# Query matrix first, pieces behind the context, and wider VectorE instructions in an eight-core transformer layer

## The chip, the cores and the metric

The kernel runs on the eight cores of one Trainium2 chip, each with its own eighth of the batch (8 of 64 sequences) and no exchange between them. The metric is device time in microseconds of the slowest core. TensorE is PE in the profile, VectorE DVE, ScalarE ACT, GpSimd POOL, SyncE SP; a weight load of TensorE is PEld.

## The reference, cut to what matters

```python
def layer(x, ctx):                      # x (64, 32, 512), ctx (64, 257, 512)
    t = layernorm(x); Q = t @ Wq.T + bq; K = ctx @ Wk.T + bk
    x = x + softmax(Q @ K.T / sqrt(512)) @ ctx
    h = layernorm(x)
    q, k, v = (h @ ((qw - 8) * scales_by_group_of_128)).split_heads   # 32, 8 and 8 heads of 128
    q, k = rope(q), rope(k)             # x*cos + rotate_half(x)*sin
    x = x + causal_softmax(q @ k.T / sqrt(128)) @ v, heads joined, @ dequantised(qw_o)
    y = layernorm(x)
    return x + mx(silu(mx(y) @ mx4(w_gate).T) * (mx(y) @ mx4(w_up).T)) @ mx4(w_down).T
    # mx, mx4: rounded to 6 and 4 bits with one shared exponent for a block of 32
```

## The kernel before, in words

A core has 256 tokens (two halves of 128) and runs through five stages. What one engine does is a list in program order; engines meet at semaphores, and each stands at its next wait until it is met.

**Head.** `ln_stats` and `ln_apply` normalise X on DVE, PE turns it, ACT copies it out (line 1030). PE forms Q with WqT (line 418, ACT adds the bias at 1039), then Q·Wk, "K'" (line 426, copied out at 1044), the bias scores (431), the scores against the turned context (`scores_x`, line 440, keys_in), and the weighted sums of the context (`attend`, line 462, one group of eight matmuls for each half T and each 128 keys h, each behind its own semaphore ctx_in[T][h]). DVE does `softmax_x`, `finish_x` and `residual_x`; then X is normalised again, turned (`turn_x1`, with `stay_busy` matmuls of line 472 between) and split in a high half (ACT, line 1058) and a low half (`x1_low`, line 787). SP issues all loads of this stage in one order on one queue: x, consts, the two scale tables, feed-forward chunks 0 and 1, WqT, the biases, Wk, chunks 2 and 3, eight ctx_t, the last context row, eight ctx. POOL issues the integer weight "pieces": 0 and 1 as soon as ctx_in[1][0] is full (line 1196), 2 when chunk 4 has landed, 3 when chunk 5 has.

**Projections.** 24 units of 256 output columns go through PE (`project`, line 499) in 27 staggered steps, four groups of 128 inputs each; behind each group ACT rescales the bank by a ratio of scales (`scale_bank`, line 1072), and behind the last one copies it out (`unit_out`, line 1087). DVE turns each integer piece into f16 (`zero_point`, line 754) before PE reads it, and forms the rotary products (`rope_products`, line 859): for each of 20 units, one instruction with the cosines and one with the sines. Between them stand the scores of four pairs of key heads (`scores`, `softmax_1`, `softmax_2`, `context`).

**Feed-forward weights.** They are rounded to 4 bits beside all this. ACT takes absolute values (`ff_sizes`, line 1025) at fixed steps: chunk 4 behind step 1, chunk 5 behind step 2. Chunk c is loaded by SP only when its buffer is free; chunks 4 and 5 only behind piece_in[0], that is when piece 0 has landed. DVE works on pairs of chunks: `ff_masked`, then `ff_maxima`, which halves the blocks of 32 by pairwise maxima (line 681, then 690 four times), then `ff_floor`, `ff_rounded`, `ff_capped`, `ff_last`. `FF_PART_STEP` and `FF_PART_HEAD` say by hand behind which step these parts stand; ff_step counts them, 15 for a pair of chunks.

**Heads.** `output(h)` (line 576) for 32 heads, rescaled by ACT (line 1132) or, for the heads that are not in SCALAR_HEADS, half by DVE (`scale_output`, line 927), with the last scores and the feed-forward rounding still beside it.

**Feed-forward.** Third normalisation, quantised X, gate and up (608), their product, quantised, down (633), out.

Of the kernel before, what the change touches and what calls it, by code (L numbers as in the profile page):

```python
# [27 lines left out]
P = 128  # L28
S = 32
# [22 lines left out]
FF_STEPS = 15  # L52
# [26 lines left out]
def const_table():  # L79
# [8 lines left out]
    return np.concatenate([np.cos(freqs), np.sin(freqs), -np.sin(freqs), causal, *own, np.full((P, 1), -0.5), np.eye(P)], 1).astype(np.float32)  # L88


def build(nc, x, ctx, ctx_t, wq_t, bq, wk, bk, pieces, s_qkv, s_o, ff, consts, out):
# [9 lines left out]
    with es:  # L101
# [47 lines left out]
        cosT, sinT = CT[:, 0:S].unsqueeze(1).to_broadcast([P, 2, S]), CT[:, S:3 * S].rearrange("p (h i) -> p h i", h=2)  # L149
        causal = CT[:, 3 * S:5 * S].bitcast(BF16)  # L150
        own = CT[:, 5 * S:5 * S + NT * B].rearrange("p (t b) -> p t b", t=NT)
        mhalf = CT[:, 5 * S + NT * B:5 * S + NT * B + 1]
        ident = CT[:, 5 * S + NT * B + 1:5 * S + NT * B + 1 + P]
# [191 lines left out]
        def _(sp):  # L345
            def load_ff(c):
                if c >= FF_SLOTS:
                    sp.wait_ge(ff_step, FF_STEPS * ((c - FF_SLOTS) // 2) + 12 + c % 2)
                sp.dma_start(FA[:, c % FF_SLOTS], ff[:, FF_CHUNK * c:FF_CHUNK * (c + 1)]).then_inc(ff_in[c % FF_SLOTS], 16)  # L349
# [13 lines left out]
            sp.dma_start(CT[:], consts).then_inc(consts_in, 16)  # L363
            sp.dma_start(SQ[:], s_qkv).then_inc(scales_in, 16)
# [3 lines left out]
            sp.dma_start(WqT, wq_t.rearrange("(k p) d -> p k d", p=P)).then_inc(wq_in, 16)  # L368
            sp.dma_start(bqS, bq).then_inc(bias_in, 16)
            sp.dma_start(bkS, bk).then_inc(bias_in, 16)  # L370
            sp.dma_start(Wk, wk.rearrange("(k p) d -> p k d", p=P)).then_inc(wk_in, 16)
            load_ff(2)
            load_ff(3)
            for b in range(QB):
                load_keys(b)
# [26 lines left out]
        def _(pe):  # L402
# [80 lines left out]
            stay_busy(2, 10)  # L483
# [171 lines left out]
        def _(v):  # L655
# [653 lines left out]
```

## Time and profile before

| what | us |
|---|---|
| three runs | 236.92, 239.04, 239.58 |
| median | 239.04 |
| the profiled execution, slowest core (5), first to last instruction | 236.9 |
| its other cores | 228.0 to 235.4 |
| DVE busy on core 5 | 190.5 |
| ACT busy on core 5 | 157.3 |

No second time is given for the profiled execution: its span on the slowest core agrees with the lowest of the three runs. Loads of one kind, from the page's list of DMA issues: x 512 KB, consts 152.5, scale tables 96 and 64, feed-forward chunks 704 each, WqT and Wk 1024 each, ctx_t 514 each, ctx 512 each, pieces 512 each as stored (they are read as four-byte integers, so 1024 from memory).

A group's "mean ns" is one instruction's own duration; neighbours overlap by some 0.08 us, so that a pair is shorter than two means. A timeline row with x8 is a merged run of eight instructions. "<-" names what ended the idle time in front of it.

### The profile page before, as it was taken

The page shows a single profiled execution, that of the slowest core. Times are in us where ns is not written, and L with a number is a line of the kernel's source. Part 1 is how long each engine was busy: PE and PEld are TensorE (multiplying, and loading weights), DVE is VectorE, ACT ScalarE, POOL GpSimd, SP SyncE. Part 2 cuts the span into 40 slices and gives each one's busy share as a digit, 9 for nine tenths or more (in the row PEclk, how much of TensorE's full clock was granted, in tenths as well). Part 3 has the DMA queues.
Part 4 walks back from the last instruction along what each step waited for, and adds up shares of the span by engine and source line. Part 5 has one row for each costly group of instructions (what it writes and reads, how often), then busy time and mean ns, then how long its engine had stood idle before and what let it go on. Part 6 is the DMA issues. An engine that isn't in the chain of part 4 may idle for free.

```text
span 236.9 us, 4321 instructions; the slowest of 8 cores (228.0 to 236.9 us)
## 1 busy us (share of the span) xinstructions
PE 192.3 (81%) x1667; PEld 122.0 (52%) x1667; DVE 190.5 (80%) x315; ACT 157.3 (66%) x375; POOL 26.3 (11%) x41
## 2 busy tenths in 40 slices
PE   0329899899668678987997978789989899999954
PEld 0218686315334455644675655467846577644421
DVE  0899981657649999999999987896699595698992
ACT  2231511302799998999879999884999499854321
POOL 0200000030110000000000112000000000021770
PEclk9999886877888888888688888686888589999999
DMA  5989999997599988199525876990999309000002
GB/s 147 268 298 297 345 326 328 332 192 158 165 166 216 194 176 235 27 201 214 89 35 89 145 104 121 138 176 6 167 203 174 69 0 125 0 1 3 0 0 89
DMA packets 27587, 35.62 MB, mean 150 GB/s; under 512 B 18472, under 2 KB 18856, under 8 KB 27568
## 3 DMA queue, kind: packets, MB, share of 16 engines
q1 hardware_dynamic: 24688, 24.87, 39.7%
q0 software_dynamic: 2880, 10.49, 27.3%
q8 instruction: 13, 0.21, 0.3%
q14 instruction: 6, 0.05, 0.1%
HBM read 40.99 MB, written 0.52 MB: 175 GB/s over the span
## 4 chain that ended last, share of the span: by engine, by line
PE 30%; ACT 28%; SPq 15%; DVE 14%; DMA 6%; issue 4%; POOL 1%; POOLq 1%; ACTq 0%; DVEq 0%
ACT ps L1072 16%; PE ps L576 8%; SPq L359 7%; PE ps L499 6%; DMA region<-ctx 6%; PE ps L472 5%; PE ps L527 4%; ACT region L1087 4%; ACT FT L1025 4%; SPq L361 3%; SPq L349 2%; PE ps L541 2%; ACT ps L1132 2%; DVE region L900 2%; DVE region L957 1%
## 5 line engine op out<-in xcount | busy, mean ns | idle before, releaser
L499 PE MATMUL ps<-lnT,WR 128*128 128x256 f16 x384 | 62.0, 308 | 16.2 <-ACT ps L1072 14.5
L1072 ACT ACTIVATE ps<-ps,RQ 128x256 f32<-128x256 f32 x144 | 59.8, 615 | 6.5 <-PE ps L499 6.5
L499 PEld LDWEIGHTS ps<-lnT,WR 128*128 128x128 f16 x384 | 35.5, 106 | 41.2 <-ACT ps L1072 31.6
L1132 ACT ACTIVATE ps<-ps,RO 128x256 f32<-128x256 f32 x98 | 37.3, 511 | 5.4 <-PE ps L576 5.1
L576 PE MATMUL ps<-region,WR 128*128 128x256 f16 x256 | 37.6, 306 | 2.8 <-DVE ps L927 1.5
L576 PEld LDWEIGHTS ps<-region,WR 128*128 128x128 f16 x256 | 25.8, 107 | 13.2 <-issue 5.4
L1191 POOL DMA_DIRECT2D WR<-pieces x20 | 11.5, 577 | 124.9 <-PE ps L499 78.9
L1087 ACT ACTIVATE region<-ps,SQ 128x256 f32<-128x256 f32 x48 | 24.4, 654 | 1.1 <-PE ps L499 1.1
L859 DVE TENSOR_TENSOR region<-region,CT 128x512 f32<-128x512 f32 x32 | 20.5, 682 | 1.5 <-ACT region L1087 1.4
L717 DVE TENSOR_TENSOR FI<-FA,FI 128x1408 f16<-128x1408 f32 x12 | 19.1, 1616 | 0.0
L1025 ACT ACTIVATE FT<-FA 128x1408 bf16<-128x1408 bf16 x12 | 18.0, 1500 | 0.5 <-DMA FA<-ff 0.5
L900 DVE TENSOR_TENSOR region<-ps,region 128x512 f16<-128x512 f32 x16 | 10.2, 681 | 5.5 <-ACT region L1103 5.4
L418 PE MATMUL ps<-region,WR 128*128 128x256 f32 x32 | 9.4, 466 | 5.8 <-DMA WR<-wq_t 5.8
L754 DVE TENSOR_SCALAR WR<-WR 128x2048 f16<-128x2048 bf16 x20 | 13.7, 684 | 0.0
L541 PE MATMUL ps<-region 32*128 32x128 f32 x128 | 11.6, 331 | 1.2 <-DVE region L900 1.2
L527 PE MATMUL ps<-region 64*32 64x128 f32 x512 | 11.9, 335 | 0.0
L541 PEld LDWEIGHTS ps<-region 32*128 32x128 f32 x128 | 9.8, 230 | 3.6 <-issue 3.6
L472 PE MATMUL ps<-FM 128*128 128x512 bf16 x45 | 11.5, 409 | 0.0
L418 PEld LDWEIGHTS ps<-region,WR 128*128 128x128 f32 x32 | 7.6, 241 | 7.6 <-DMA WR<-wq_t 6.2
L406 PE MATMUL ps<-CT,XN 128*128 128x128 f32 x16 | 3.8, 400 | 8.7 <-DVE XN L668 8.7
L1103 ACT ACTIVATE region<-ps 128x512 f16<-128x512 f32 x16 | 9.1, 652 | 2.4 <-PE ps L541 2.4
L608 PE MATMUL ps<-region 128*128 128x512 bf16 (+1 forms) x48 | 10.1, 357 | 0.7 <-DVE region L979 0.5
(118 smaller groups left out, 267.3 us busy)
## 6 DMA issues: line engine op xcount, KB each, us to landing
WR<-pieces POOLq DMA_DIRECT2D x20, 512.0 KB, 6.9
FA<-ff SPq DMA_DIRECT2D x12, 704.0 KB, 9.1
region<-ctx_t SPq DMA_DIRECT2D x8, 514.0 KB, 17.1
region<-ctx SPq DMA_DIRECT2D x8, 512.0 KB, 14.8
WR<-wq_t SPq DMA_DIRECT2D x1, 1024.0 KB, 12.8
WR<-wk SPq DMA_DIRECT2D x1, 1024.0 KB, 15.0
X<-x SPq DMA_DIRECT2D x1, 512.0 KB, 5.2
out<-region SPq DMA_DIRECT2D x2, 256.0 KB, 2.1
```

The source lines that it names most:

```text
L418: mm = pe.matmul(ps[:, m // 2, m % 2 * TOK:(m % 2 + 1) * TOK], WqT[:, k, m * P:(m + 1) * P], xnT[:, k], start=(k == 0), stop=(k == KC - 1))
L472: pe.matmul(ps[:, bank], FM[:, 0, 0:P], FM[:, 0, P:P + 512], start=True, stop=True)
L499: mm = pe.matmul(ps[:, PROJECT_BANK[b], m * TOK:(m + 1) * TOK], w, lnT[:, z, g], start=(g == 0 and m == 0 and z == 0), stop=(z == 1), skip ...
L527: mm = pe.matmul(ps[S * j:S * (j + 1), 3 + kv, q * P:(q + 1) * P], KR[at, z, b * S:(b + 1) * S], QR[at, p % 2, o, h, b * P:(b + 1) * P], s ...
L541: mm = pe.matmul(context_bank(j)[:, kv * REP:(kv + 1) * REP, q], V[at, p % 3, kv, q], PT[at, p % 2, kv, q], start=True, stop=True, tile_po ...
L576: mm = pe.matmul(ps[:, bank, n % 2 * TOK:(n % 2 + 1) * TOK], w, CX[:, z, h], start=(h < 2 and n % 2 == 0 and z == 0), stop=(z == 1), skip_ ...
L717: v.tensor_tensor(FI[:].bitcast(F16)[:, at_k], FA[:, (2 * c + k) % FF_SLOTS], FI[:, at_k], ALU.mult).then_inc(ff_step, 1)
L859: ins = v.tensor_tensor(dst, src, t.unsqueeze(2).to_broadcast([P, 2, B, S]), ALU.mult)
L1025: act.activation(FT[:, c % 2 * FF_CHUNK:(c % 2 + 1) * FF_CHUNK], FA[:, c % FF_SLOTS].bitcast(BF16).rearrange("p (n h) -> p n h", h=2)[:, : ...
L1072: ins = act.activation(at, at, ACT.Identity, scale=RQ[:, g, 2 * u + m:2 * u + m + 1])
L1087: ins = act.activation(dst[:, m], ps[:, PROJECT_BANK[b], m * TOK:(m + 1) * TOK], ACT.Identity, scale=SQ[:, KC - 1, 2 * u + m:2 * u + m + 1])
L1132: ins = act.activation(at, at, ACT.Identity, scale=RO[:, h, n:n + 1])
```

## The change

The loads of SP are put in another order: WqT and the biases stand behind consts, ahead of the scale tables and chunks 0 and 1; ctx_t 0 to 3 stand ahead of chunks 2 and 3. POOL waits for ctx_in[1][1] in place of ctx_in[1][0] ahead of pieces 0 and 1. PE's loops of K' have the input group k outside and wait for one group at a time, and so does `scores_x`. ACT sizes chunk 1 in place of chunk 2 between the bias additions, chunk 2 behind them. Of the first `stay_busy` two matmuls go. On DVE `ff_capped(1)` moves ahead of `residual_x(1)`, and `ff_last(1)` ahead of `zero_point(1)`. The two rotary products become one instruction over a table that holds the cosines twice (16 KB more in consts), the two score turns of `softmax_1` one, and the last three of the four halvings of `ff_maxima` one tensor_reduce; the step count falls from 15 to 13.

```diff
@@ -85,7 +85,7 @@
     own = [np.arange(8)[None, :] == 4 * T + np.arange(P)[:, None] // S for T in range(2)]
-    return np.concatenate([np.cos(freqs), np.sin(freqs), -np.sin(freqs), causal, *own, np.full((P, 1), -0.5), np.eye(P)], 1).astype(np.float32)
+    return np.concatenate([np.cos(freqs), np.cos(freqs), np.sin(freqs), -np.sin(freqs), causal, *own, np.full((P, 1), -0.5), np.eye(P)], 1).astype(np.float32)
@@ -146,11 +146,11 @@
-        cosT, sinT = CT[:, 0:S].unsqueeze(1).to_broadcast([P, 2, S]), CT[:, S:3 * S].rearrange("p (h i) -> p h i", h=2)
-        causal = CT[:, 3 * S:5 * S].bitcast(BF16)
-        own = CT[:, 5 * S:5 * S + NT * B].rearrange("p (t b) -> p t b", t=NT)
-        mhalf = CT[:, 5 * S + NT * B:5 * S + NT * B + 1]
-        ident = CT[:, 5 * S + NT * B + 1:5 * S + NT * B + 1 + P]
+        turns = CT[:, 0:4 * S].rearrange("p (o h i) -> p o h i", o=2, h=2)
+        causal = CT[:, 4 * S:6 * S].bitcast(BF16)
+        own = CT[:, 6 * S:6 * S + NT * B].rearrange("p (t b) -> p t b", t=NT)
+        mhalf = CT[:, 6 * S + NT * B:6 * S + NT * B + 1]
+        ident = CT[:, 6 * S + NT * B + 1:6 * S + NT * B + 1 + P]
@@ -345,7 +345,7 @@
                 if c >= FF_SLOTS:
-                    sp.wait_ge(ff_step, FF_STEPS * ((c - FF_SLOTS) // 2) + 12 + c % 2)
+                    sp.wait_ge(ff_step, FF_STEPS * ((c - FF_SLOTS) // 2) + 10 + c % 2)
                 sp.dma_start(FA[:, c % FF_SLOTS], ff[:, FF_CHUNK * c:FF_CHUNK * (c + 1)]).then_inc(ff_in[c % FF_SLOTS], 16)
@@ -361,18 +361,18 @@
             sp.dma_start(CT[:], consts).then_inc(consts_in, 16)
+            sp.dma_start(WqT, wq_t.rearrange("(k p) d -> p k d", p=P)).then_inc(wq_in, 16)
+            sp.dma_start(bqS, bq).then_inc(bias_in, 16)
+            sp.dma_start(bkS, bk).then_inc(bias_in, 16)
             sp.dma_start(SQ[:], s_qkv).then_inc(scales_in, 16)
             load_ff(1)
-            sp.dma_start(WqT, wq_t.rearrange("(k p) d -> p k d", p=P)).then_inc(wq_in, 16)
-            sp.dma_start(bqS, bq).then_inc(bias_in, 16)
-            sp.dma_start(bkS, bk).then_inc(bias_in, 16)
             sp.dma_start(Wk, wk.rearrange("(k p) d -> p k d", p=P)).then_inc(wk_in, 16)
+            for b in range(QB):
+                load_keys(b)
             load_ff(2)
             load_ff(3)
-            for b in range(QB):
-                load_keys(b)
             for b in range(QB, B):
@@ -420,12 +420,13 @@
             pe.wait_ge(bias_in, 32)
-            pe.wait_ge(qt_ready, KC)
-            for m in range(KC):
-                for k in range(KC):
+            for k in range(KC):
+                pe.wait_ge(qt_ready, k + 1)
+                for m in range(KC):
                     mm = pe.matmul(ps[:, 2 + m // 2, m % 2 * TOK:(m % 2 + 1) * TOK], Wk[:, k, m * P:(m + 1) * P], QT[:, k],
-                                   start=(k == 0), stop=(k == KC - 1))
-                mm.then_inc(qp_done, 1)
+                                   start=(k == 0 and m % 2 == 0), stop=(k == KC - 1), skip_group_check=True)
+                    if k == KC - 1 and m % 2 == 1:
+                        mm.then_inc(qp_done, 1)
             for T in range(NT):
@@ -434,8 +435,8 @@
                 pe.wait_ge(keys_in[T], 16 * QB)
-                pe.wait_ge(qp_ready, KC)
                 for k in range(KC):
+                    pe.wait_ge(qp_ready, k + 1)
                     for j in range(QB):
@@ -480,7 +481,7 @@
             turn_x1(0)
-            stay_busy(2, 10)
+            stay_busy(2, 8)
             turn_x1(1)
@@ -683,18 +684,19 @@
                 at, fi, half = FF_STEPS * c, FI[:, 0:FF_PAIR // 2], MX // 2
-                for k in range(2, 6):
-                    half //= 2
-                    v.wait_ge(ff_step, at + k)
-                    to = famax.unsqueeze(2) if half == 1 else elements(fi, MX // 2, 0, half)
-                    v.tensor_tensor(to, elements(fi, MX // 2, 0, half), elements(fi, MX // 2, half, half), ALU.max).then_inc(ff_step, 1)
+                half //= 2
+                v.wait_ge(ff_step, at + 2)
+                v.tensor_tensor(elements(fi, MX // 2, 0, half), elements(fi, MX // 2, 0, half), elements(fi, MX // 2, half, half),
+                                ALU.max).then_inc(ff_step, 1)
+                v.wait_ge(ff_step, at + 3)
+                v.tensor_reduce(famax, elements(fi, MX // 2, 0, half), AX.X, ALU.max).then_inc(ff_step, 1)
                 top, cap, least = (t.bitcast(U16) for t in (famax, fcap, fleast))
-                v.wait_ge(ff_step, at + 6)
+                v.wait_ge(ff_step, at + 4)
                 v.tensor_scalar(top, top, float(FF_ONE), None, ALU.subtract).then_inc(ff_step, 1)
-                v.wait_ge(ff_step, at + 7)
+                v.wait_ge(ff_step, at + 5)
                 v.tensor_scalar(cap, top.unsqueeze(2).to_broadcast([P, FF_BLOCKS, 2]), EXPBITS >> 16, 0x40, ALU.bitwise_and,
                                 ALU.bitwise_or).then_inc(ff_step, 1)
-                v.wait_ge(ff_step, at + 8)
+                v.wait_ge(ff_step, at + 6)
                 v.tensor_scalar(least, cap, float(0x40 + (2 << 7)), None, ALU.subtract).then_inc(ff_step, 1)
@@ -825,14 +827,14 @@
             ln_apply(2, 0, x1n_ready)
+            ff_capped(1)
             residual_x(1)
             x1_low(1)
-            ff_capped(1)
+            ff_last(1)
             zero_point(1)
-            ff_last(1)
@@ -850,14 +852,12 @@
                     wait(v, s_done, NT * (p - 1))
-                src = TB[:, m % 3].rearrange("p h (b i) -> p h b i", i=S)
-                for o, t in enumerate((cosT, sinT)):
-                    if what == "k":
-                        dst = U[:, o].rearrange("p h (b i) -> p h b i", i=S)
-                    else:
-                        dst = QR[:, p % 2, o].rearrange("p h (b r i) -> p h b r i", b=B, r=REP)[:, :, :, r]
-                    ins = v.tensor_tensor(dst, src, t.unsqueeze(2).to_broadcast([P, 2, B, S]), ALU.mult)
-                ins.then_inc(rope_mul, 1)
+                src = TB[:, m % 3].rearrange("p h (b i) -> p h b i", i=S).unsqueeze(1).to_broadcast([P, 2, 2, B, S])
+                if what == "k":
+                    dst = U.rearrange("p o h (b i) -> p o h b i", i=S)
+                else:
+                    dst = QR[:, p % 2].rearrange("p o h (b r i) -> p o h b r i", b=B, r=REP)[:, :, :, :, r]
+                v.tensor_tensor(dst, src, turns.unsqueeze(3).to_broadcast([P, 2, 2, B, S]), ALU.mult).then_inc(rope_mul, 1)
@@ -874,9 +874,7 @@
                 n = 6 * p
-                for kv in range(2):
-                    ins = v.transpose(S2[:, kv * NT * P:(kv + 1) * NT * P], ps[:, 3 + kv, 0:NT * P])
-                ins.then_inc(s_step, 1)
+                v.transpose(S2.rearrange("p (k c) -> p k c", k=2), ps[:, 3:5, 0:NT * P]).then_inc(s_step, 1)
                 v.wait_ge(s_step, n + 1)
@@ -1030,17 +1028,17 @@
             ff_sizes(0)
-            ff_sizes(1)
             act.wait_ge(bias_in, 32)
                 if m == 2:
-                    ff_sizes(2)
+                    ff_sizes(1)
                 act.wait_ge(qt_done, m // 2 * 2 + 2)
                                bias=bqS[:, m:m + 1]).then_inc(qt_ready, 1)
+            ff_sizes(2)
             ff_sizes(3)
             for m in range(KC):
-                act.wait_ge(qp_done, m // 2 * 2 + 2)
+                act.wait_ge(qp_done, m // 2 + 1)
                 act.activation(QP[:, m], ps[:, 2 + m // 2, m % 2 * TOK:(m % 2 + 1) * TOK], ACT.Copy).then_inc(qp_ready, 1)
@@ -1193,7 +1191,7 @@
             root(1)
-            po.wait_ge(ctx_in[1][0], 32)
+            po.wait_ge(ctx_in[1][1], 32)
             load_piece(0)
```

## Rows read from the trace of the kernel before

**Rows 1.** The page: GB/s moved by the DMA engines in 40 slices of 5.92 us.
```profile
GB/s 147 268 298 297 345 326 328 332 192 158 165 166 216 194 176 235 27 201 214 89 35 89 145 104 121 138 176 6 167 203 174 69 0 125 0 1 3 0 0 89
```

**Rows 2.** All cores: span and mean granted TensorE clock.
```profile
core 2: 234.2 us, clock 0.845
```

**Rows 3.** Timeline, core 5, 0 to 66 us: start, us, engine line op [idle before <-releaser].
```profile
16.47 9.41 PE L418 MATMUL ps<-region,WR 128*128 128x256 f32 x32 [5.77 <-DMA WR<-wq_t]
...
26.91 8.66 PE L426 MATMUL ps<-region,WR 128*128 128x256 f32 x32 [1.02 <-ACT region L1039]
...
37.51 5.74 PE L440 MATMUL ps<-region 128*32 128x257 f32 x64
...
40.95 0.48 DVE L767 TENSOR_SCALAR region<-ps,small 128x257 f32<-128x257 f32 x1 [3.17 <-PE ps L440]
...
47.53 1.29 POOL L1191 DMA_DIRECT2D WR<-pieces  x2 [38.58 <-DMA region<-ctx]
...
49.73 1.26 PE L462 MATMUL ps<-region 128*32 128x512 f32 x8
...
51.17 0.55 DVE L668 TENSOR_SCALAR XN<-X,small 128x512 f32<-128x512 f32 x1 [0.68 <-POOL small L1187]
...
51.54 1.83 PE L462 MATMUL ps<-region 128*32 128x512 f32 x8 [0.55 <-DMA region<-ctx]
...
54.21 3.17 PE L472 MATMUL ps<-FM 128*128 128x512 bf16 x10
...
55.26 0.90 SPq L349 DMA_DIRECT2D FA<-ff  x2
...
59.37 0.69 PE L499 MATMUL ps<-lnT,WR 128*128 128x256 f16 x4
...
62.25 0.58 POOL L1191 DMA_DIRECT2D WR<-pieces  x1 [6.31 <-DMA FA<-ff]
...
63.20 1.39 ACT L1025 ACTIVATE FT<-FA 128x1408 bf16<-128x1408 bf16 x1
```

**Rows 4.** One line's DMAs: pieces on core 5, issue to landing.
```profile
DMA to landing us min/median/max: 5.7/6.9/12.0
```

**Rows 5.** Timeline of ACT, the sizing of chunk 4: core 0, then core 2.
```profile
62.56 1.38 ACT L1025 ACTIVATE FT<-FA 128x1408 bf16<-128x1408 bf16 x1 [0.85 <-DMA FA<-ff]
...
60.83 1.39 ACT L1025 ACTIVATE FT<-FA 128x1408 bf16<-128x1408 bf16 x1
```

**Rows 6.** Timeline of ACT, the last key-softmax exponential: core 5, then core 2.
```profile
152.41 0.63 ACT L1098 ACTIVATE region<-region 128x512 f32<-128x512 f32 x1
...
149.71 0.63 ACT L1098 ACTIVATE region<-region 128x512 f32<-128x512 f32 x1
```

**Rows 7.** Waits of ACT, core 5, 66 to 152 us: in total, times, longest; the whole answer.
```profile
ACT ps L1072 <- PE ps L499: 4.1, 6, 0.9
ACT region L1087 <- PE ps L499: 1.1, 1, 1.1
```

**Rows 8.** Groups by form, core 5: busy us, mean ns of one.
```profile
L859 DVE TENSOR_TENSOR region<-region,CT 128x512 f32<-128x512 f32 x32 | 20.5, 682 | 1.5 <-ACT region L1087 1.4
...
L878 DVE STREAM_TRANSPOSE region<-ps 128x256 f32<-128x256 f32 x8 | 3.1, 424 | 1.8 <-PE ps L527 1.8
...
L957 DVE TENSOR_REDUCE region<-region 128x16 f32<-128x512 f32 x4 | 2.7, 686 | 0.1
...
L957 DVE TENSOR_REDUCE region<-region 128x11 f32<-128x352 f32 x2 | 1.0, 520 | 0.1
```

**Rows 9.** Timeline, core 5: the two rotary products of one tile.
```profile
81.56 1.28 DVE L859 TENSOR_TENSOR region<-region,CT 128x512 f32<-128x512 f32 x2
```

**Rows 10.** Chain of waits, core 5, 152 to 206 us: start, us, what.
```profile
175.32 0.42 DVE FI L690
...
176.84 0.20 DVE small L693
...
184.70 1.78 PE ps L576 x8
```

More of the change, by code:

```diff
@@ L51 @@
 FF_ONE = 0x13
-FF_STEPS = 15
+FF_STEPS = 13
 UNIT8 = 16.0
@@ L708, in ff_floor @@
                 at = FF_STEPS * c
-                v.wait_ge(ff_step, at + 9)
+                v.wait_ge(ff_step, at + 7)
                 v.tensor_tensor(by_block(FM[:, c]), by_block(FM[:, c]), of_block(fleast), ALU.max).then_inc(ff_step, 1)
-                v.wait_ge(ff_step, at + 10)
+                v.wait_ge(ff_step, at + 8)
                 v.tensor_scalar(FI[:].bitcast(U16), FM[:, c].bitcast(U16), -1.0, float(254 << 7), ALU.mult, ALU.add).then_inc(ff_step, 1)
             def ff_rounded_chunk(c, k):
-                v.wait_ge(ff_step, FF_STEPS * c + 11)
+                v.wait_ge(ff_step, FF_STEPS * c + 9)
                 at_k = slice(k * FF_CHUNK, (k + 1) * FF_CHUNK)
@@ L728, in ff_last @@
             def ff_last(c):
-                v.wait_ge(ff_step, FF_STEPS * c + 14)
+                v.wait_ge(ff_step, FF_STEPS * c + 12)
                 v.tensor_tensor(FM[:, c], FM[:, c], FI[:].bitcast(F16), ALU.mult).then_inc(ff_step, 1)
```

## The prediction

> **What bounds the kernel now.** I read the page's rate of the DMA engines first, then the timeline of the head, then ACT's waits, then the chain of waits, and last the groups by form. Differences are worked out on core 5, the slowest of the profiled execution, and checked on core 2.
>
> The head is bound by bytes. All that stands before the last context row block is x, consts, scale tables, four chunks, two matrices, eight ctx_t and eight ctx: 14.2 MB by the list of loads. The slices of 5.92 us sum to 13.9 MB at 47.4 us [rows 1], so the queue never rests, and PE waits for the last ctx until 51.54 [rows 3]. But PE is not far behind: it could have taken that group at 49.73 + 1.26 = 50.99 [rows 3]. Byte bound and PE bound are a tie, so only both together give something.
>
> The projections are bound by ACT. Between 66 and 152 us ACT idles 5.2 us in all, and only for PE, never for DVE [rows 7]. From the sizing of chunk 4 to the exponential that ends the stage is 152.41 - 63.20 = 89.2 us on core 5 and 149.71 - 60.83 = 88.9 on core 2 [rows 3, 5, 6]: a constant, though the one started 2.4 us later. What counts of the head is therefore when ACT gets past that sizing, not when the first matmul runs. On core 0 that sizing already waits 0.85 us for its chunk [rows 5].
>
> From 171 to 185 us the chain runs over DVE, and PE waits for it at 184.70 [rows 10].
>
> **The change part by part: query matrix first.** WqT had two chunks and the scale tables ahead, 1.6 MB, 5.4 us at 298 GB/s [rows 1]. Q so starts at 11.1 in place of 16.47 and ends at 20.5, by 9.41 us [rows 3]. Wk has the same bytes ahead as before; 4.4 MB were moved at 18.4 us, and what is moved is full some 2 to 2.6 us later (the last ctx: 14.2 MB moved at 48.5, had pieces not come in, full at 51.5), so Wk is there at 21.0. K' runs from 21.1 to 29.8 (8.66 us), where it ran from 26.91. Group by group waiting removes the wait for all four bias additions, which is hidden behind Wk now. Bias scores end at 32.0.
>
> Here the 5.4 us are mostly given back. Chunk 3 now has ctx_t 0 to 3 ahead of it: 8.0 MB, moved at 29.5, full at about 31.7. ACT stands there ahead of copying K' out (it must size chunks 2 and 3 first), so K' is out from 33.3 on. `scores_x(0)` runs near 33.6 to 36.5, and `scores_x(1)` needs ctx_t 4 to 7, 10.0 MB, moved at 35.8, full near 38.2: later than PE would want them, 0.7 us after 37.51, where the first scores began before [rows 3]. DVE gets chunk 3 at 33.3, needs 6.5 us for `ff_scales(1)` and `ff_floor(1)`, and reaches the first softmax at 39.8, against 40.95 [rows 3]. With the same distance from there, PE is ready for the last `attend` group at 50.99 - 1.15 = 49.8. The scale tables come some 3 us later; `ratios` moves, and nothing waits for it before the projections.
>
> **Pieces behind the context.** POOL issued pieces 0 and 1 at 47.53, 4 us ahead of the last ctx landing at 51.54 [rows 3], and each is read as 1 MB. Without them the last 0.4 MB after 47.4 us take 1.2 us, and with 1.6 to 2.6 us until full that is 50.2 to 51.2; I take 50.3. The last group ends at 51.6 (53.37 before). `ff_capped(1)`, 1.62 us put ahead of `residual_x(1)`, stands behind an `ln_apply(2)` that ended at 51.72, 10.8 us behind the first softmax [rows 3]; by the same distance it ends at 39.8 + 10.8 + 1.6 = 52.2, so 0.6 of that is lost to DVE. From the end of the group to the first projection were 59.37 - 53.37 = 6.0 us. Ten busy matmuls are 3.17 us [rows 3], two are 0.6; I take 0.4 as gain (0 to 0.6). First projection: 57.7, by this path.
>
> What is late next is the piece itself. Issued at 50.3 it needs 5.7 us at best on this core, 6.9 in the median [rows 4]; it took 55.26 - 47.53 = 7.7 with context beside it [rows 3]. I take 5.7, since the queue is empty: 56.0. `zero_point(0)` and `x1_low(1)` behind it, 0.7 each, allow the first projection at 57.4. SP is behind that landing too: chunks 4 and 5 are issued on piece_in[0], so at 56.0 and not 55.26, and POOL's pieces 2 and 3 behind the chunks. Chunk 4 took 62.25 - 55.26 = 7.0 at most, POOL's own start included [rows 3]; I take 6.7. It lands at 62.7. ACT would be there at 57.7 + 63.20 - 59.37 = 61.5 and waits 1.2 us. The sizing starts at 62.7 in place of 63.20: **0.5 us gained** on core 5, with all other engines' earlier work turned into waiting. Bounds: piece in 5.0 us, no wait, 1.7 gained; 7.7 us, sizing at 64.7, 1.5 lost. Core 2, at 60.83 before, comes to 62.7 as well: 234.2 + 1.9 = 236.1 [rows 2], still below core 5's 236.4.
>
> The Trainium skill, page "DMA: Bandwidth & Descriptors", section "Anatomy of one DMA", has a fixed 2.0 us and the bytes at 436 GB/s; for a piece that would be 4.4 us as an estimate, and chunk 4 would land ahead of ACT: the second rival below. No row here is that short; the trace so far is against it.
>
> **Wider instructions.** Two rotary products last 1.28 us [rows 9], one is 0.682 for 512 elements; the two reductions of 512 and 352 differ by 0.166 us, 1.04 ns an element [rows 8]. One of 1024 is 0.682 + 0.53 = 1.215: 0.07 saved, 20 times, 1.3 us. A score turn of 512 costs 0.424 + 0.27 = 0.69 in place of some 0.77: 0.08, four times. The four halvings take 176.84 - 175.32 = 1.52 us [rows 10]; the first, 0.44, stays, a reduction of 704 elements is 0.686 + 0.20 = 0.89: 0.19 saved, six times, 1.1 us. If it read 16-bit data at twice that rate, 0.55 would be saved. Nothing in the rows speaks for an added cost by the number of groups: 16 groups and 11 have the same fixed part of 0.15 [rows 8]; for 88 none is shown. No gain is the other bound of all three.
>
> The Trainium skill, "VectorE: DVE Perf Modes", "The perf-mode tier table", says that tensor_reduce has only the mode of one element a cycle, for bf16 too, while tensor_tensor reaches two. By it the reduction is 0.89, by a doubled rate 0.52 and 2.2 us less in sum; the sum above goes by the rows.
>
> So DVE has 2.7 us less. Beside the projections ACT covers it: ACT waits never for DVE [rows 7]. On the path lie the last products (0.1), the last turn (0.1) and one `ff_maxima` (0.2); for the places where PE waits for a `zero_point` I add 0.15. **0.55 us gained.**
>
> Sum: 0.5 + 0.55 = 1.05 from 236.9 in the profiled execution. That one agrees with the lowest of three runs; carried to the median, 239.04, I forecast 238.0.
>
> **The rivals.** 1. *Late pieces, slower.* POOL's new wait lets the queue run dry, piece 0 takes 7.7 us as now, chunk 4 lands at 64.7 and ACT starts its 89 us then: 1.5 lost, 0.55 gained, 240.0. It decides from a landing of piece 0 more than 6.8 us after its issue (50.3 + 6.8 + 6.7 = 63.8, less the 0.55). For it speaks the median of 6.9 [rows 4], against it that those shared the engines with chunks. 2. *The whole head.* Piece 0 in 5 us or less: ACT doesn't wait, 1.7 + 0.55, 236.8. 3. *Widths reach the path.* DVE is busy nearly throughout; if its lateness delays PE, and by it ACT, in ways that the waits hide, another 1.7 us come: 236.3. Against it: the two rows of ACT's waits. With rival 2 it makes 235.1. 4. *The widths do nothing*: four-dimensional patterns or 88 short groups cost what the fewer instructions save; 238.6.
>
> **How the numbers follow.** Forecast 0.45 (own range 237.2 to 239.2), rival 1 0.17, rival 2 0.17, rival 3 alone 0.08 and with 2 0.06, rival 4 0.07. The runs of before spread by 2.7 us, and about 1% is what a measurement of this kernel can tell from no change: 236.65 and 241.4. Faster by more holds rival 3 in both forms, less than half of rival 2 and an edge of the forecast, 0.26; slower by more needs rival 1 with a late core, 0.08; between them 0.66. The range, from rivals 2 with 3 to rival 1: 235.3 to 240.4.
>
> **What would show it.** Q near 11 us, K' near 21, first scores delayed to 33 or later, the last ctx near 50.3, piece 0 within 6 us of its issue, first projection near 57.6, ACT's sizing of chunk 4 ended by a DMA near 62.7 on most cores; from there 89 us to the last exponential, as before. DVE instructions of 1.2 us (rotary), 0.7 (turn), 0.9 (reduction). It is wrong if ACT doesn't wait for chunk 4, if the 89 us shrink, or if piece 0 takes over 7 us.

## The result, and the profile after

The changed kernel takes 239.95 us (median of 20, 238.85 to 242.51), the kernel before 238.57 beside it (median of 20, 236.50 to 241.41). The ratio is 1.0071, 95% interval 1.0048 to 1.0095: slower by 0.7%, where 0.4% faster was forecast. The profiled execution spans 233.3 to 239.3 us by core, 239.3 on core 7. Its own time, 241.07, lies 1.8 us above that span, as it does in every run here (1.8 in the mean), so the 236.9 of the kernel before stands for some 238.7 us, not for the lowest of the runs. Ratios, spans and counts leave out disturbed executions (one half of the chip over 1% longer than the other at a lower granted clock, or over 1.5% above the fastest of the kernel), while medians and the profiled executions of e1 and e3 below do not.

Timeline of the head after, core 7, the slowest, first what came as forecast (rows of before: [rows 3]):

```profile
11.35 9.78 PE L418 MATMUL ps<-region,WR 128*128 128x256 f32 x32 [2.40 <-DMA WR<-wq_t]
20.97 7.07 PE L426 MATMUL ps<-region,WR 128*128 128x256 f32 x32
33.57 3.65 PE L441 MATMUL ps<-region 128*32 128x257 f32 x32 [3.85 <-ACT region L1042]
38.06 1.95 PE L441 MATMUL ps<-region 128*32 128x257 f32 x32 [0.83 <-DMA region<-ctx_t]
39.80 0.49 DVE L769 TENSOR_SCALAR region<-ps,small 128x257 f32<-128x257 f32 x1
```

The whole matrix stage is 5 to 6 us earlier, and by the first softmax, 39.80 for 40.95, all but 1.2 us is given back, at the two waits that were named: PE for ACT, which sizes chunks 2 and 3 ahead of copying K' out, then for ctx_t. The same core from the last context on:

```profile
51.48 1.07 PE L463 MATMUL ps<-region 128*32 128x512 f32 x8 [1.28 <-DMA region<-ctx]
51.73 1.29 POOL L1189 DMA_DIRECT2D WR<-pieces  x2 [44.54 <-DMA region<-ctx]
53.04 0.56 POOL L1185 TENSOR_TENSOR small<-small,CT 128x1 f32<-128x1 f32 x1
53.64 0.55 DVE L669 TENSOR_SCALAR XN<-X,small 128x512 f32<-128x512 f32 x1 [3.53 <-POOL small L1185]
54.10 1.62 DVE L728 TENSOR_TENSOR FM<-FM,small 128x2816 bf16<-128x2816 bf16 x1
55.64 0.75 DVE L783 SCALAR_TENSOR_TENSOR X<-ps,small,X 128x512 f32<-128x512 f32 x1
59.20 0.82 SPq L349 DMA_DIRECT2D FA<-ff  x2
59.21 0.69 DVE L756 TENSOR_SCALAR WR<-WR 128x2048 f16<-128x2048 bf16 x1 [0.48 <-DMA WR<-pieces]
60.90 0.60 PE L500 MATMUL ps<-lnT,WR 128*128 128x256 f16 x4 [0.16 <-issue]
65.34 1.38 ACT L1023 ACTIVATE FT<-FA 128x1408 bf16<-128x1408 bf16 x1 [0.70 <-DMA FA<-ff]
65.61 0.58 POOL L1189 DMA_DIRECT2D WR<-pieces  x1 [7.46 <-DMA FA<-ff]
```

The row at 53.64 is the one to see: DVE idles 3.53 us for a value of one column that POOL makes in 0.56 us (`root(2)`, row 53.04). POOL's statistics were ready long before; POOL stood at its wait for the last context (44.54 us idle in the row at 51.73) and then issued two pieces. Behind it `ln_apply(2)`, `ff_capped(1)` and `residual_x(1)` are late, the last at 55.64. Before, core 5, it came at 53.43, and `ln_apply(2)` waited for POOL 0.68 us [rows 3]:

```profile
53.43 0.75 DVE L781 SCALAR_TENSOR_TENSOR X<-ps,small,X 128x512 f32<-128x512 f32 x1 [1.71 <-PE ps L462]
```

The chain of waits names the other half, on the same core (start, us, what):

```profile
38.25 13.19 DMA region<-ctx
...
51.73 7.45 DMA WR<-pieces
...
59.20 6.12 DMA FA<-ff
...
65.61 7.45 DMA WR<-pieces
```

Behind the context three transfers hang on one another, piece, chunk, piece, and the chain runs through them with no engine's work between. Before, core 5, it ran from the last context on over PE and ACT. ACT's waits after, core 7, 66 to 157 us, against [rows 7]:

```profile
ACT ps L1070 <- PE ps L500: 4.1, 5, 2.8
ACT FT L1023 <- DMA FA<-ff: 2.7, 3, 1.5
ACT region L1085 <- PE ps L500: 0.7, 1, 0.7
```

There is now a wait for chunks, 2.7 us (0.70 of it ahead of chunk 4 itself), which core 5 of the kernel before has not at all. Four of the eight cores have such waits after, 0.7 to 2.7 us. And the queue runs dry. Windows of 2 us, core 7 after, then core 5 before; the last two columns are the DMA engines' busy share and GB/s:

```profile
46.00:48.00 2.00, 2.00 (x16) 0.39 (x8) 0.94 (x1) 0.00 (x0) 0.00 (x0) 0.65 1.01 313
48.00:50.00 2.00, 2.00 (x14) 0.45 (x10) 1.67 (x4) 0.00 (x0) 0.00 (x0) 1.00 0.45 164
50.00:52.00 2.00, 0.72 (x12) 0.16 (x8) 0.11 (x1) 0.00 (x0) 0.27 (x1) 1.00 0.10 40
52.00:54.00 2.00, 0.55 (x8) 0.00 (x0) 0.36 (x1) 0.00 (x0) 1.59 (x3) 1.00 0.09 12
```
```profile
48.00:50.00 2.00, 2.00 (x12) 0.50 (x10) 1.90 (x3) 0.00 (x0) 0.81 (x2) 0.81 0.75 156
50.00:52.00 2.00, 1.45 (x12) 0.16 (x8) 0.96 (x4) 0.00 (x0) 0.56 (x1) 0.78 1.04 202
52.00:54.00 2.00, 2.00 (x12) 0.70 (x5) 0.57 (x1) 0.00 (x0) 0.00 (x0) 0.50 1.14 178
```

Groups by form, DVE, after: the wider instructions (busy us, mean ns of one).

```profile
L860 DVE TENSOR_TENSOR region<-region,CT 128x1024 f32<-128x1024 f32 x16 | 19.4, 1219 | 2.6 <-ACT region L1085 2.5
L692 DVE TENSOR_REDUCE small<-FI 128x88 bf16<-128x704 bf16 x6 | 5.3, 886 | 0.2
L877 DVE STREAM_TRANSPOSE region<-ps 128x512 f32<-128x512 f32 x4 | 2.9, 713 | 2.5 <-PE ps L528 2.5
```

1219, 886 and 713 ns, forecast as 1215, 890 and 690. DVE's busy time falls from 190.5 us (core 5 before) to 188.5 (core 7 after), where 2.7 less was forecast.

### The profile page after: what moved, and what is told of

Same layout as the page of the kernel before. It is cut to its first block, busy times and chain, and to the rows that moved or that the text cites. A ratio compares the mean times of both kernels' runs of the same rounds, so it can differ in the third digit from the quotient of the medians.

```text
span 239.3 us, 4281 instructions; the slowest of 8 cores (233.3 to 239.3 us)
## 1 busy us (share of the span) xinstructions
PE 178.9 (75%) x1665; PEld 114.3 (48%) x1665; DVE 188.5 (79%) x279; ACT 156.8 (66%) x375; POOL 26.5 (11%) x41
## 4 chain that ended last, share of the span: by engine, by line
DVE 37%; PE 15%; SPq 15%; DMA 14%; ACT 10%; issue 5%; POOL 1%; POOLq 1%; DVEq 0%; ACTq 0%
SPq L359 7%; DMA WR<-pieces 6%; PE ps L577 6%; DVE region L860 6%; DMA region<-ctx 6%; DVE FI L719 4%; ACT ps L1070 4%; SPq L361 3%; DVE WR L756 3%; PE ps L473 3%; DMA FA<-ff 3%; DVE region L898 2%; SPq L349 2%; DVE FM L712 2%; PE ps L528 2%
## 5 line engine op out<-in xcount | busy, mean ns | idle before, releaser
L500 PE MATMUL ps<-lnT,WR 128*128 128x256 f16 x384 | 58.3, 292 | 22.9 <-ACT ps L1070 18.4
L1070 ACT ACTIVATE ps<-ps,RQ 128x256 f32<-128x256 f32 x144 | 58.3, 562 | 6.4 <-PE ps L500 6.3
L577 PE MATMUL ps<-region,WR 128*128 128x256 f16 x256 | 33.5, 277 | 5.1 <-ACT ps L1130 2.9
L577 PEld LDWEIGHTS ps<-region,WR 128*128 128x128 f16 x256 | 23.2, 99 | 14.3 <-issue 8.1
L1023 ACT ACTIVATE FT<-FA 128x1408 bf16<-128x1408 bf16 x12 | 17.2, 1436 | 16.7 <-DMA FA<-ff 16.7
L1085 ACT ACTIVATE region<-ps,SQ 128x256 f32<-128x256 f32 x48 | 22.9, 595 | 0.7 <-PE ps L500 0.7
L860 DVE TENSOR_TENSOR region<-region,CT 128x1024 f32<-128x1024 f32 x16 | 19.4, 1219 | 2.6 <-ACT region L1085 2.5
L679 DVE TENSOR_SCALAR FM<-FT 128x2816 uint16<-128x2816 uint16 x6 | 5.3, 891 | 8.8 <-ACT FT L1023 8.8
L542 PE MATMUL ps<-region 32*128 32x128 f32 x128 | 9.8, 293 | 3.2 <-DVE region L898 3.2
L528 PE MATMUL ps<-region 64*32 64x128 f32 x512 | 11.1, 294 | 0.7 <-issue 0.7
L473 PE MATMUL ps<-FM 128*128 128x512 bf16 x43 | 11.1, 412 | 0.0
L542 PEld LDWEIGHTS ps<-region 32*128 32x128 f32 x128 | 8.2, 194 | 5.2 <-issue 5.2
```

The costliest lines, as they stand in the source:

```text
L473: pe.matmul(ps[:, bank], FM[:, 0, 0:P], FM[:, 0, P:P + 512], start=True, stop=True)
L500: mm = pe.matmul(ps[:, PROJECT_BANK[b], m * TOK:(m + 1) * TOK], w, lnT[:, z, g], start=(g == 0 and m == 0 and z == 0), stop=(z == 1), skip ...
L542: mm = pe.matmul(context_bank(j)[:, kv * REP:(kv + 1) * REP, q], V[at, p % 3, kv, q], PT[at, p % 2, kv, q], start=True, stop=True, tile_po ...
L577: mm = pe.matmul(ps[:, bank, n % 2 * TOK:(n % 2 + 1) * TOK], w, CX[:, z, h], start=(h < 2 and n % 2 == 0 and z == 0), stop=(z == 1), skip_ ...
L860: v.tensor_tensor(dst, src, turns.unsqueeze(3).to_broadcast([P, 2, 2, B, S]), ALU.mult).then_inc(rope_mul, 1)
L1023: act.activation(FT[:, c % 2 * FF_CHUNK:(c % 2 + 1) * FF_CHUNK], FA[:, c % FF_SLOTS].bitcast(BF16).rearrange("p (n h) -> p n h", h=2)[:, : ...
```

## The experiments

Working theory: the time went to the moved issue of pieces, by what it holds back, and the head's reordering and the widths are harmless. Rivals: the reordering of the head itself, or the widths, cost time.

One table holds all. Ratios are against the kernel before on the same chip: e1 to e4 ran on one, e5 to e8 on a second, e9 to e12 on a third, where the kernel before has medians of 238.62, 238.16 and 237.50. "Span" is the mean span of the cores with a mean granted clock of 0.88 or more, over the executions that the ratio counts (standard error 0.1 to 0.25, 0.4 for e2); for the kernel before it is 232.6 on each of the three chips of the experiments. The changed kernel was measured apart from them, beside its own 20 runs of the kernel before. "Low" counts the others (for the kernel before on the three chips together; its median is that beside the changed kernel). The stage columns are means of eight cores in the profiled execution: last ctx landed, piece 0 issued and landed, `ln_apply(2)`, first projection, chunk 4 landed, its sizing on ACT. The columns of one kernel differ by core by 1 to 3 us, so differences of some tenths say little. All are worked out from the runs' times and traces; "late" and "early" say which ctx semaphore POOL waits for.

```
                        median  ratio [95%]             span   low     ctx  issue piece0 ln(2)  proj chunk4 sizing
before                  238.57  1                       232.6  60/448  50.5  47.8  54.4  50.4  57.9  61.0  61.9
after (late)            239.95  1.0071 [1.0048, 1.0095] 235.7  0/152   51.2  51.5  58.0  53.4  61.1  64.6  65.2
e1_head_only            239.70  1.0052 [1.0007, 1.0096] 234.6  0/80    50.9  51.2  57.4  53.3  60.7  63.7  64.7
e2_widths_only          238.32  0.9960 [0.9925, 0.9996] 231.9  22/56   50.5  47.8  54.6  49.7  58.5  60.7  62.3
e3_root2_first          238.35  1.0033 [0.9985, 1.0080] 233.9  0/88    50.4  51.0  57.2  50.9  59.0  63.6  63.6
e4_pieces_early         235.79  0.9888 [0.9834, 0.9942] 232.2  0/48    50.6  48.3  54.8  51.0  58.4  61.1  62.3
e5_order_only (early)   236.99  0.9963 [0.9926, 1.0000] 232.5  0/80    50.6  48.0  55.3  50.8  58.3  61.3  62.3
e6_late_pieces_only     240.89  1.0106 [1.0058, 1.0153] 234.7  8/48    51.2  51.5  57.9  53.4  60.8  64.4  65.0
e7_wq_first_only        236.92  1.0006 [0.9962, 1.0049] 232.1  2/88    50.9  48.4  54.7  50.3  58.6  60.8  62.3
e8_chunks_free          238.35  1.0035 [0.9992, 1.0077] 234.5  0/88    50.8  51.1  58.4  53.0  60.4  53.0  64.3
e9_root2_chunks_free    238.91  1.0052 [1.0006, 1.0098] 233.5  0/72    50.9  51.3  58.4  50.3  59.8  53.1  63.8
e10_early_again         236.20  0.9942 [0.9909, 0.9976] 232.3  0/88    50.6  48.0  55.2  50.9  58.5  61.2  62.4
e11_widths_wq_first     235.79  0.9908 [0.9872, 0.9944] 231.6  0/80    50.8  48.3  55.1  50.2  58.4  61.4  62.0
e12_early_capped_late   235.97  0.9938 [0.9905, 0.9972] 232.1  0/88    50.6  48.2  54.9  51.2  57.7  61.4  62.0
```

**Which half: e1 and e2.** e1 is the changed kernel with the old, narrower DVE instructions; e2 the kernel before with the wider ones.

> The new head alone, the old VectorE instructions. Theory A (the head costs, the widths give): slower than the kernel before by 1.2% (0.8 to 1.6), since ScalarE's sizing of chunk 4 stands near 65 us as in the changed kernel (62 before) and no narrower VectorE work gives 1 to 2 us back. Rival B (the widths cost, by their patterns, and the head is neutral): within 0.3% of before.

> The wider instructions alone, the old head. Theory A: 0.2 to 0.8% faster than before (0.5 us by the path worked out, up to 2 us if VectorE's lateness matters beside the projections). Rival B: slower by 0.4 to 1%.

The head alone is slower, 1.0052, the widths alone faster by 0.4%, 0.1 to 1.8 us by the interval; forecast were 0.55. So the loss is in the head. e1 and e5 (below) differ by POOL's semaphore alone: 1.0052 with late pieces, 0.9963 with early ones.

**The moved issue alone: e6.**

```
-            po.wait_ge(ctx_in[1][0], 32)
+            po.wait_ge(ctx_in[1][1], 32)
```

> The kernel before with POOL waiting for ctx_in[1][1] in place of ctx_in[1][0], nothing else. Theory D+C (a piece issued 3 us later brings chunk 4 and ScalarE's sizing some 3 us later, and root(2) behind it the first projection): sizing of chunk 4 near 65 us, slower by 1.0 to 1.8%. If the late pieces cost only together with the new order: within 0.5% of before.

One changed semaphore in the kernel before costs 1.1%, and its stage columns are those of the changed kernel: piece 0 at 57.9, sizing at 65.0.

**Back again: e4, and e10, the same kernel on another chip.** The changed kernel with `ctx_in[1][0]`.

> The changed kernel with POOL waiting for ctx_in[1][0] again: pieces 0 and 1 are issued near 47.5 us. Theory D: sizing of chunk 4 back near 62 us and 1.0 to 1.5% faster than the changed kernel, 0.3 to 0.8% faster than before. If the other parts of the head (order of loads, ScalarE's and VectorE's order) cost, it stays slower than before by over 0.3%.

> The same kernel as e4: the changed kernel with the pieces issued as before the change. If e4 (ratio 0.9888, 6 runs) was the kernel and not the chip, it is 236 to 237 again, ratio 0.988 to 0.993, and beats e11 and the kernel before. If e4 was luck, it is 238 and e5 (0.9963) is the better guide.

0.9888 and 0.9942: faster than both kernels, the intervals of the two touch. With e6 and e1 that makes three pairs of kernels in which one semaphore index costs about 1% or more; that the late issue is the cause of the loss is shown. Timeline of e10, core 7, to be laid beside the same core of after:

```profile
47.96 1.29 POOL L1189 DMA_DIRECT2D WR<-pieces  x2 [40.36 <-DMA region<-ctx]
49.79 0.56 POOL L1185 TENSOR_TENSOR small<-small,CT 128x1 f32<-128x1 f32 x1 [0.54 <-DVE small L664]
50.39 0.55 DVE L669 TENSOR_SCALAR XN<-X,small 128x512 f32<-128x512 f32 x1 [0.68 <-POOL small L1185]
50.85 1.62 DVE L728 TENSOR_TENSOR FM<-FM,small 128x2816 bf16<-128x2816 bf16 x1
52.38 0.74 DVE L783 SCALAR_TENSOR_TENSOR X<-ps,small,X 128x512 f32<-128x512 f32 x1
55.58 0.82 SPq L349 DMA_DIRECT2D FA<-ff  x2
62.14 1.38 ACT L1023 ACTIVATE FT<-FA 128x1408 bf16<-128x1408 bf16 x1 [0.74 <-DMA FA<-ff]
```

POOL has the pieces out before DVE's statistics are there, so `root(2)` waits for DVE and not DVE for POOL, 0.68 us for 3.53. The last context isn't later for it (50.6 us).

**What the late issue holds back: e3, e8, e9.** e3 moves `root(2)` ahead of POOL's new wait, e8 takes the wait for piece_in[0] ahead of chunks 4 and 5 from SP, e9 does both.

```
+            root(2)
             po.wait_ge(ctx_in[1][1], 32)
             load_piece(0)
             load_piece(1)
-            root(2)
```
```
-            sp.wait_ge(piece_in[0], 16)
```

> The changed kernel with POOL's root(2) ahead of its wait for the last context block. Theory C (the x chain is late because root(2) stands behind the pieces on POOL): ln_apply(2) near 50.5 us in place of 53 to 54, residual_x(1) right behind the last attend group, first projection 2 to 3 us earlier. Theory D (the landing of piece 0 and of chunk 4 behind it sets the start of the projections' steady part): ScalarE's sizing of chunk 4 stays at 64 to 66 us, and the time moves by less than 0.3% although the first projection is earlier.

> The changed kernel with chunks 4 and 5 issued right behind the context, without SP's wait for piece 0. Theory D (ScalarE waits for chunk 4): the sizing of chunk 4 comes at the end of step 1, near 64 us, with no wait for a DMA; but piece 0 shares the engines with the chunks and lands later than 58 us, so that the first projection is later (61.5 to 63). Faster than the changed kernel by under 0.5%, or slower.

> The changed kernel with late pieces, but root(2) ahead of POOL's wait and chunks 4 and 5 not behind piece 0. The third part of the new wait is then the landing of piece 0 itself, which the first projection needs. If the three are all of the price, the first projection stays near 59 (58.98 in e3, where piece 0 landed at 57.2 and zero_point(0) followed), against 58.4 with early pieces, and the time is 0.6 us over that of e10: some 237. If late pieces cost by something else as well (DMA engines that are shared longer), the time stays at 238.3, as e3 and e8.

Where two kernels differ by the late issue alone, it costs 2.1 us of span (before 232.6 and e6 234.7 on one chip; e5 232.5 and e1 234.6 on two). The changed kernel's own 235.7 stands 1 us above e6 and e1, whose stage columns are nearly its own, and it was measured apart, so the 3.4 from it to e10 may hold a part of the chip's own. With `root(2)` freed, 1.7 of span are left over early pieces (e3 and e4, same chip), with the chunks freed 2.2 (e8 over e10), with both 1.2 (e9 and e10, same chip). By the one base or the other `root(2)` alone is worth 0.4 to 1.8 us and the chunks' wait nothing to 1.2, each with a standard error of some 0.25, and the ratios don't separate them: those of e3, e8 and e9 have intervals that overlap each other and that of after's. What is shown of `root(2)` is the stages: `ln_apply(2)` 53.4 and 50.9, first projection 61.1 and 59.0; the sizing then starts with the landing of chunk 4 on seven of eight cores (four of eight in after). e3's piece 0 goes out 0.5 us earlier than after's in the mean, so even there part of the difference isn't `root(2)`.

e9 missed the first branch of its expectation: the first projection is at 59.8, not 59, and the time 1.1% above that of e10 by the ratios (1.0052 and 0.9942), not 0.6 us. That leans to its second branch, that late pieces cost by something else as well; piece 0 lands no earlier than in after (58.4). Timeline of e9, core 4:

```profile
49.65 0.55 POOL L1184 TENSOR_TENSOR small<-small,CT 128x1 f32<-128x1 f32 x1 [41.45 <-DVE small L663]
51.25 1.29 POOL L1188 DMA_DIRECT2D WR<-pieces  x2 [1.05 <-DMA region<-ctx]
54.72 1.27 POOL L1188 DMA_DIRECT2D WR<-pieces  x2
58.65 0.69 DVE L755 TENSOR_SCALAR WR<-WR 128x2048 f16<-128x2048 bf16 x1 [3.31 <-DMA WR<-pieces]
60.04 0.60 PE L499 MATMUL ps<-lnT,WR 128*128 128x256 f16 x4 [2.70 <-DVE lnT L788]
64.25 1.38 ACT L1022 ACTIVATE FT<-FA 128x1408 bf16<-128x1408 bf16 x1
```

`root(2)` is out at 49.65, and DVE now stands 3.31 us for the piece, with `x1_low(1)` (L788) queued behind that `zero_point(0)`; PE waits 2.70 for it. With the chunks free, POOL also issues pieces 2 and 3 at 54.72, beside piece 0 on its way, which takes 7.2 us in the mean for 6.5 in after. SP's old wait may have been keeping the engines clear for piece 0. That this contention makes the 0.7 us is argued, not shown.

**The parts of the new order: e5, e7, e11, e12.** e5 is the new order with early pieces and the old widths. e7 is the kernel before with only these lines ahead of the scale tables:

```
+            sp.dma_start(WqT, wq_t.rearrange("(k p) d -> p k d", p=P)).then_inc(wq_in, 16)
+            sp.dma_start(bqS, bq).then_inc(bias_in, 16)
+            sp.dma_start(bkS, bk).then_inc(bias_in, 16)
             sp.dma_start(SQ[:], s_qkv).then_inc(scales_in, 16)
```

e11 is e7 with the wider instructions; e12 is e10 with `ff_capped(1)` back behind `x1_low(1)` and `ff_last(1)` back behind `zero_point(1)`.

> The new head with pieces 0 and 1 at their old place, and the old VectorE instructions: the order of loads and of ScalarE's, TensorE's and VectorE's work alone. Theory E (the new order keeps the granted TensorE clock of the cores above 0.88, where a quarter of the cores run at 0.80 to 0.85 with the old head, and those are the slowest): no core below 0.88, 0.5 to 0.9% faster than before. Rival F (the 1.1% of the kernel with early pieces comes from the widths): within 0.3% of before.

> The kernel before with WqT and the two biases ahead of the scale tables and chunks 0 and 1 in SP's order, nothing else. Theory E, if it is the early start of Q (and the rest of TensorE behind it) that keeps the clock: few or no cores below 0.88 and 0.3 to 0.9% faster than before. If the clock hangs on the pause ahead of the first scores, which this order does not make, a quarter of the cores stay below 0.88 and the time stays within 0.3%.

> The kernel before with the wider instructions and the query matrix moved ahead, nothing else of the new head. e7 showed WqT first alone to end the low clock (4 of 96 cores), with the same median, and the widths alone gave 0.9960. If the rest of the new order (keys ahead of chunks 2 and 3, waits by group, ff_capped(1) earlier) gives nothing, this is level with e10: 236.5, ratio 0.991. If that rest is worth the difference of e5 and e7, it is 0.4% better or worse than e10.

> e10 with ff_capped(1) back at its old place behind x1_low(1). The prediction's term: ff_capped(1), 1.62 us, put ahead of residual_x(1), costs DVE 0.6 us there and gives it back between x1_low(1) and zero_point(1). With chunk 4 the wait that ends last, neither counts: same as e10 within 0.2%. If DVE sets the first projection, residual_x(1) comes 1.6 us earlier (51.5 in place of 53.1) and the time is up to 0.6 us less than e10.

e5 and e7 are not told apart by their ratios, nor are e10, e11 and e12. e12 has its first projection 0.8 us earlier than e10 (57.7 for 58.5) and its sizing 0.4 us, and no time from it that the intervals of 0.3% would show (0.9938 and 0.9942). Nothing of the new order beyond WqT first shows a gain; e11 without it has the shortest span, 231.6 for 232.3, 0.7 us with a standard error of 0.25, too little to rank them. e11's 0.9908 is also more than its parts show alone (0.9960 for the widths, 1.0006 for WqT first); the intervals allow a plain sum of some 0.5%, and more isn't explained.

**The clock.** Nothing in the prediction named it. Windows of the kernel before (the last three columns are the mean granted clock, the DMA share and GB/s), core 5, then core 6 in the same execution:

```profile
0.00:26.00 26.00, 11.43 (x40) 9.03 (x40) 18.63 (x33) 7.32 (x9) 1.53 (x6) 1.00 0.86 261
26.00:40.00 14.00, 13.09 (x76) 10.61 (x80) 8.27 (x14) 3.35 (x7) 0.00 (x0) 0.77 1.00 330
66.00:152.00 86.00, 71.54 (x816) 46.21 (x816) 79.95 (x126) 80.84 (x200) 8.66 (x16) 0.80 0.75 143
```
```profile
0.00:26.00 26.00, 11.14 (x41) 8.90 (x42) 19.79 (x34) 8.37 (x11) 1.52 (x6) 1.00 0.91 271
26.00:40.00 14.00, 13.01 (x116) 9.88 (x115) 9.43 (x21) 3.47 (x10) 0.00 (x0) 1.00 0.98 325
66.00:152.00 86.00, 67.23 (x844) 45.95 (x844) 84.12 (x134) 82.97 (x206) 9.08 (x16) 0.94 0.76 149
```

And the changed kernel, core 7:

```profile
0.00:26.00 26.00, 16.66 (x64) 13.85 (x65) 13.62 (x28) 6.79 (x9) 1.53 (x6) 1.00 0.90 269
26.00:40.00 14.00, 9.31 (x90) 5.92 (x88) 13.29 (x16) 3.85 (x6) 0.00 (x0) 0.76 0.98 313
66.00:152.00 86.00, 66.29 (x807) 44.01 (x808) 74.97 (x93) 79.87 (x197) 9.33 (x17) 0.90 0.74 141
```

Core 5 is granted 0.80 of full speed (2.4 GHz) in the mean of the projections, core 6, nearly as busy, 0.94. With the old loading order 90 of 552 core executions (16%) had a mean under 0.88, always both cores of a pair (0 and 1, 2 and 3, ...); with WqT first, 2 of 952. In the table that is the column "low". Over all executions, also those that the ratio leaves out, it is 188 of 888 and 36 of 1088. e7, where only those loads move, has 2 of 88, the kernel before on its chip 14 of 120, which as one pair of cores in 44 against seven in 60 could be chance; e7 and e11 together, the two without the rest of the new order, have 2 of 168 against 30 of 304 on their two chips. On the three chips the low cores of the kernel before span 234.1 to 234.8 us, its others 232.6. What that is worth on the slowest core isn't settled: the counted executions of the kernel before with a low core have medians of 238.35, 237.94 and 237.56 on the three chips, those without 237.19, 236.81 and 237.20, 0.4 to 1.2 us apart, but the ratio of e7, 1.0006, shows no gain. That ratio leaves out many of the executions in question; the medians over all of them are 236.92 for e7 and 238.16 for the kernel before on its chip. Why the order matters stays open. PE is busy for 11 us ahead of 26 in the old one and for 17 in the new one, but cores 5 and 6 of the kernel before did the same work there and were granted different clocks.

## Why the prediction was wrong, by its own steps

The forecast was 238.0, faster by 1.05 us; the kernel is slower by 0.7%, some 1.7 us. The steps that failed are three terms of the head: the 1.2 us that the last context was to gain, the 5.7 us for piece 0 "since the queue is empty", and the 0.6 us for what POOL's new wait holds up. On the sizing of chunk 4 they add up: 65.2 in the mean for 62.7, of which 1.95 are the landing of piece 0 (1.2 its later issue, 0.75 its flight) and 0.6 the cores on which the projections reach the sizing only after the chunk has landed; chunk 4's own flight was 0.1 shorter.

Its first rival, "late pieces, slower", had 240.0, and 239.95 came. Direction and path are right, the number is partly luck: it had piece 0 landing at 58.0, as measured, but as 50.3 + 7.7 and not 51.5 + 6.45, below the 6.8 that was to decide for it; it too knew nothing of `root(2)`; and its 0.95 us of loss were added to a base of 239.04 where 238.57 was measured beside the change, against a loss of 1.7 by the ratio.

- **Q and K'**: forecast 11.1 and 21.1, measured 11.35 and 20.97. K' took 7.07 us and not 8.66: the 8.66 was read on core 5 at a granted clock of 0.81 in that stretch, core 7 after had 1.00, and core 6 of the kernel before, also at 1.00, had 7.14. Scores at 33.6 and 38.2: 33.57 and 38.06. First softmax 39.8: 39.80. Right, with the waits named; they hid the miss at K'.
- **The last ctx**, forecast 50.3 for the pieces moved away, 1.2 us gained: failed. It landed at 51.2 in the mean, against 50.5 before; kernels with early pieces have 50.5 to 50.9, those with late ones 50.4 to 51.2. The step took the pieces' bytes as competing with the context's. Without any piece the engines of core 7 are at 0.45 of their time in 48 to 50 us and at 0.10 in 50 to 52, while the context still lands at 51.4; so before, the pieces used engines that the context left idle.
- **What the new wait holds up**, 0.6 us for `ff_capped(1)` alone: failed. The step followed DVE's own order and SP's, and set `ln_apply(2)` by its old distance from the first softmax, 50.6. It never named what stands behind the wait on POOL: `root(2)`. Measured 53.4 (mean), 2.8 late, and e3, which moves it ahead, has 50.9. `ff_capped(1)` itself: 0.8 us at the first projection and none in the time beyond 0.3% (e12). On the first projection this is the largest miss, on the sizing it is the smaller part, 0.6.
- **First projection** 57.7, measured 61.1 (60.9 on core 7), from the steps above: on core 7 the projection follows `x1_low(1)`, which is late with `ln_apply(2)`, and `zero_point(0)` waited only 0.48 us for its piece.
- **Piece 0**, "5.7 us, since the queue is empty", issued at 50.3: failed twice. The issue was at 51.5, because the context was not earlier, and the flight 5.2 to 7.8 us by core, 6.45 in the mean. 50.3 + 5.7 = 56.0 became 51.5 + 6.45 = 58.0. An empty queue was not the best case here: on core 7 there are 2 us after the issue with hardly a byte, as the window 52 to 54 shows. Its own sign of being wrong, "over 7 us", came on three of eight cores (7.2, 7.45 and 7.8), core 7 among them. Why the flight differs so between cores isn't shown.
- **Chunk 4**, 6.7 us behind that landing: 64.6 - 58.0 = 6.6, right. The sizing 62.7 came at 65.2. ACT's wait at it, 1.2 forecast, is 0.70 on core 7, since the first projection was late as well: chunk and projection are nearly a tie, and so e8, which has chunk 4 at 53.0 in place of 64.6, brings the sizing only from 65.2 to 64.3. The forecast had a DMA end the wait "on most cores"; it did on four of eight.
- **89 us from the sizing to the last exponential**, "a constant": 88.3 in the mean of after, 88.6 before, but not a constant. It was read on cores 5 and 2, both at a low clock (0.84). The six cores of the kernel before at 0.84 to 0.85 have 88.6 to 90.0, core 6 at 0.96 and core 7 at 0.95 have 86.8 and 87.3, and e4 and e10, where no core is low, 87.0 and 87.6. So late pieces cost behind the sizing as well, 0.7 us against e10: 2.8 at the sizing and 0.7 behind it make 3.5, and the two kernels' spans differ by 3.4. On core 7 after it is 90.9 (87.5 on that of e10), with 2.0 us of waits for chunks 6 and 7 in it. With the chunks freed (e8, e9) it is 86.9 and 87.0. The kernel before, core 6:

```profile
60.73 1.39 ACT L1025 ACTIVATE FT<-FA 128x1408 bf16<-128x1408 bf16 x1
147.52 0.63 ACT L1098 ACTIVATE region<-region 128x512 f32<-128x512 f32 x1
```
- **From the sizing to the time.** The sizing is 3.3 us later in the mean (61.9 and 65.2), the time only some 1.7 longer. The widths (0.4% in e2) and the rarer low clock may have given back the rest; how much each did isn't separated.
- **Widths**: durations right to 25 ns, the sum 0.55 us inside the 0.1 to 1.8 of e2. The Trainium skill, page "VectorE: DVE Perf Modes", section "The perf-mode tier table", has tensor_reduce at one element a cycle; the 886 ns for 704 elements agree, a doubled rate would have shown 520.
- **The second rival** fell, and its sum was off: with a piece in 5.0 us chunk 4 lands at 50.3 + 5.0 + 6.7 = 62.0, still behind ACT's 61.5, so 1.2 us gained and not 1.7. The Trainium skill, page "DMA: Bandwidth & Descriptors", section "Anatomy of one DMA", gives 2.0 us and the bytes at 436 GB/s, as an estimate 4.4 us for a piece; the shortest flight of after is 5.2, so the trace does not agree.
- **The base**: 236.9 was taken as a lower-lying execution than the median. The span lacks 1.8 us of the time, so it was an average one.

## What to carry to other kernels

When a wait on an engine's queue is moved, list every later instruction of that engine with who waits for it, also the tiny ones: a 0.56 us instruction on the least busy engine here let VectorE stand 3.53 us and made the first projection some 2 us later. Ask of a transfer that seems to be in the way whether its bytes really compete with the ones that count, by the DMA share in windows of 2 us; here the share fell before the landing, so moving the pieces away gained nothing, and their flight of 6.45 us and the chunk's behind it then stood in the open. Read a "constant" on cores of different granted clock before you add it to a sum. Bundle less: here WqT first with the wider instructions gained 0.9% (e11, interval 0.6 to 1.3), and one semaphore index hid it.

## What the runs showed of the hardware

- Loading the query matrix before two chunks and the scale tables goes with a rarer low granted clock of a pair of cores over the whole kernel (mean under 0.88 in 2 of 952 core executions, against 90 of 552; over all executions 36 of 1088 against 188 of 888). It is always both cores of a pair, 0 and 1, 2 and 3, 4 and 5, 6 and 7. The runs don't show why.
- A piece's transfer of 1 MB, issued from POOL, takes 5.2 to 7.8 us on engines that stood at a share of 0.03 to 0.10 in 50 to 52 us, hardly less than among other transfers (6.45 in the mean, and 6.6 in the kernel before, 54.4 - 47.8).
- VectorE's tensor_reduce of 704 bf16 elements to 88 takes 886 ns, one f32 product of 1024 elements 1219 ns where two of 512 took 1.28 us together.
